# One output bias in an eight-block transformer kernel: an accumulating transfer in place of 32 products

## The chip, the cores and the metric

The kernel runs on one core of one Trainium2 chip. A core has five engines with a queue each: TensorE (PE, with its weight loads shown as PEld), VectorE (DVE), ScalarE (ACT), GpSimd (POOL) and SyncE (SP), and 16 DMA engines that they share. The metric is the device time of one execution in microseconds, as the median over several.

## What is computed

Input x is [8, 512, 512], eight blocks (batch entries) of 512 tokens by 512 features. Four layers follow each other, each with a layer norm ahead of it and a residual around it:

```python
x = x + cross_attention(layernorm(x), ctx_1024, mask)   # 16 heads of 32, 77 keys
x = x + ternary_linear(layernorm(x)) + L0_ffn_bias      # activations rounded to 8 bits
x = x + multihead(layernorm(x), ctx_1024)               # 16 heads of 64, 77 keys
x = x + spectral_linear(layernorm(x)) + L1_ffn_bias     # FFT, matrix, inverse FFT
```

The third is the one that is changed. Its end is

```python
ctx = jnp.einsum('bhqk,bkhd->bqhd', weights, v)
out = jnp.einsum('bqhd,hde->bqe', ctx, Wo) + bo
```

with ctx of [8, 512, 1024], Wo of [1024, 512] and one bias row bo of 512 numbers.

## The kernel before

**Tiles.** A block is four tiles of 128 tokens. Its residual lives in fast memory as 128 x 4 x 512 numbers of 4 bytes (1 MB): `xs(b)` is the buffer `x1` for blocks 0 and 4, and one of the three of `xr` for the rest. Every product of 16-bit numbers is made of three (high by high, high by low, low by high), in the helper `products` (L328, L329, L330), so that it keeps more digits than 16 bits hold.

**Stages.** Each block goes through stages that the code names by letters: W (query projection of the first attention), X (first attention, `("X", "pv", t)`, and the ternary layer, `("X", "f", t)`), Y (second attention: `("Y", "q", n)` the eight parts of its query projection, `("Y", n)` its eight units of scores and softmax, `("Y", "pv", n)` the products with the values) and Z (`("Z", "out", t)` the output projection of four tiles, `("Z", "f", t)` the spectral layer).

**Order.** The order of all work is written out by hand. An iteration has 18 slots; `FILLS` says which products TensorE makes in each slot and `UNITS` which unit of scores. The kernel works on several blocks at once: in iteration i, X belongs to block i, Y to block i-1 and Z out to block i-2. The first two and last iterations have lists of their own (`OWN_FILLS`, `OWN_UNITS`, ...), and `WHEN` places the preparation of weights. Each engine runs through the slots in its own program. A product that TensorE makes in one slot is drained in the next (`SLOT_DRAINS`) from one of four accumulator banks.

**A unit of softmax** goes round the engines: TensorE makes the scores; VectorE takes the maximum (L1513, L1515); ScalarE the exponential (L1157 or L1161); VectorE the sum and its reciprocal (L1528); GpSimd multiplies (`normalise`, L989); ScalarE rounds to the high half (`probs_high`, L1170); VectorE (L1533) or GpSimd (`probs_low`, L994) makes the low half; SP issues a transpose by DMA into `prT` (`turn`, L713), and TensorE reads that in `pv`. The halves lie in two buffers by turns (`ph[:, U % 2]`), so `probs_high` of a unit waits until the transpose of the unit two before it has landed. SP's other transposes are those of layer norm rows (`turn_rows`, L729) into `xT`, `xT4` and `qiT`. SP also issues all loads and stores, such as the next block's 1 MB (`load_x`, L740).

**The bias of the output projection.** At the start SP loads `bo` and `bf1` spread over the 128 partitions (`load_added`, L764). GpSimd's `added_row(n)` makes three rows of 16-bit parts of each into `added` (L946 to L954). VectorE's `inverse_output` scales the selecting matrix `pick[:, 0, :]` by the inverse of the factor with which the output is later multiplied (L1382 to L1384). In `output`, after the 24 products of a tile,

```python
pe.matmul(o, pick[:, 0, :], added[:, 0, :], start=False, stop=True).then_inc(bank_full, 1)   # L1767
```

adds the bias in the accumulator. VectorE then adds the bank to the residual (`add_to`, L1469) and takes the statistics of the next layer norm (L1416). The bias `bf1` of the spectral layer goes the same way with `pick[:, 1, :]` (L1789). The ternary layer's bias is added to the residual by GpSimd (`add_bias`, L1021).

Of the kernel before, what the change touches and what calls it, by code (L numbers as in the profile page):

```python
# [173 lines left out]
EACH = {"store": 2, "load k1": 6, "load v1": 3, "load x": 6, "load k0": 5, "load v0": 14}  # L174
OWN_HEADWISE = {0: {("Y", 3), ("X", 6), ("X", 2), ("Y", 4), ("X", 7), ("Y", 1), ("X", 4), ("X", 0)},
# [3 lines left out]
OWN_LOW = {0: {("X", 4), ("X", 6), ("Y", 5), ("X", 7)}, 1: {("X", 3), ("X", 5), ("Y", 5), ("X", 7), ("Y", 1), ("X", 4)},  # L179
           6: {("Y", 1)}, 7: {("Y", 0), ("X", 5), ("X", 1), ("X", 7), ("Y", 1), ("X", 4)}}  # L180
OWN_ROWS = {0: {(3, 2), (2, 0), (2, 2)}, 1: {(3, 2), (2, 0), (3, 0), (2, 2)}, 6: {(2, 2), (2, 0), (0, 0)},
            7: {(3, 2), (2, 0), (3, 0)}}
ROW_LOWS_BY_POOL = {(2, 0)}
OWN_ROW_LOWS = {1: {(0, 0), (2, 2)}, 6: {(2, 2), (3, 2), (2, 0), (0, 0)}, 7: set()}

# [216 lines left out]
def layers(nc, k, x, scr_k0, scr_k1, scr_v0, scr_v1, scr_mask, out, inputs):  # L402

    here = ExitStack()
    with here:
# [23 lines left out]
        ones = sb("ones", [P, P], BF16)  # L429
        pick = sb("pick", [P, 2, P], BF16)  # L430
        bound = sb("bound", [P, 2, 8], F32)
# [34 lines left out]
        tern_rows, bias_rows, pool_step, bias_in = (sem(n) for n in ("tern_rows", "bias_rows", "pool_step", "bias_in"))  # L466
        added_in, row_made, output_scaled, spectrum_scaled = (sem(n) for n in ("added_in", "row_made", "output_scaled", "spectrum_scaled"))
        row_step = sem("row_step")
# [166 lines left out]
        def _(sp):  # L635
# [66 lines left out]
            def turn(stage, u, b):  # L702
                t, half = unit_place(stage, u)
                U = UNIT[stage, u, b]
                sp.wait_ge(*probs_lo(U))
                reader = ("Y", "pv", 4 * half + 3, b - 2) if stage == "X" else ("X", "pv", t, b + 1) if b < B - 1 else ("Y", "pv", 4 * half + 3, b - 1)
                if reader in FILL:
                    sp.wait_ge(bank_full, FILL[reader] + 1)
                elif stage == "X" and b == 0 and u < 2:
                    sp.wait_ge(row_made, 2)  # L710
                elif stage == "X" and b == 0:
                    sp.wait_ge(lo_done, split_count("WF"))
                sp.dma_start_transpose(prT[:, t, half, :, :, :, :].rearrange("p h g c n -> p (h g c) n"),  # L713
                                       ph[:, U % 2, :, :, :, :].rearrange("p h g c n -> p (h g c n)")).then_inc(turned[u], 16)
# [47 lines left out]
            def load_added():  # L762
                for n, name in enumerate(("bo", "bf1")):
                    sp.dma_start(unsplit[:, n, :], a[name].partition_broadcast(P)).then_inc(added_in, 16)  # L764
# [154 lines left out]
        def _(pool):  # L919
# [23 lines left out]
            def added_row(n):  # L943
                v, o = unsplit[:, n, :], added[:, n, :]
                pool.wait_ge(added_in, 16 * 2)
                pool.tensor_scalar(o, v, 1.0, None, ALU.mult).then_inc(row_step, 1)  # L946
                pool.wait_ge(row_step, 4 * n + 1)
                pool.tensor_tensor(v[64:128, :], v[64:128, :], o[64:128, :], ALU.subtract).then_inc(row_step, 1)
                pool.wait_ge(row_step, 4 * n + 2)
                pool.tensor_scalar(o[64:128, :], v[64:128, :], 1.0, None, ALU.mult).then_inc(row_step, 1)  # L950
                pool.wait_ge(row_step, 4 * n + 3)
                pool.tensor_tensor(v[96:128, :], v[96:128, :], o[96:128, :], ALU.subtract).then_inc(row_step, 1)
                pool.wait_ge(row_step, 4 * n + 4)
                pool.tensor_scalar(o[96:128, :], v[96:128, :], 1.0, None, ALU.mult).then_inc(row_made, 1)  # L954
                pool.wait_ge(row_made, n + 1)
# [58 lines left out]
            def add_bias(j, pair, b):  # L1014
# [7 lines left out]
                ins.then_inc(biased, 1)  # L1022

            def first_rows(e):
                if rows_by_pool(*e):
# [15 lines left out]
            for g, (i, s) in enumerate(SLOTS):  # L1041
# [16 lines left out]
                if (i, s) == WHEN["POOL added row 0"]:  # L1058
                    added_row(0)
                if (i, s) == WHEN["POOL added row 1"]:  # L1060
                    added_row(1)
                for e in groups_at(g):
# [11 lines left out]
                for e in listed(BIAS, g):  # L1074
                    add_bias(*e)

        @block.scalar
# [155 lines left out]
        def _(dve):  # L1233
# [141 lines left out]
            def spectrum_factor():  # L1375
                step(dve.tensor_scalar(f[:, F_M:F_M + 1], k["inv"][:, S_WF:S_WF + 1], 4.0 / D / M_SHIFT, None, ALU.mult))
                step(dve.tensor_scalar(f[:, F_IM:F_IM + 1], k["scale"][:, S_WF:S_WF + 1], D * M_SHIFT / 4.0, None, ALU.mult))
                dve.tensor_scalar(pick[:, 1, :], pick[:, 1, :], f[:, F_IM:F_IM + 1], None, ALU.mult).then_inc(spectrum_scaled, 1)

            def inverse_output():  # L1380
                v, a = f[:, F_IOUT:F_IOUT + 1], k["scale"]
                step(dve.tensor_scalar(v, a[:, S_CTX:S_CTX + 1], a[:, S_WV1:S_WV1 + 1], None, ALU.mult))  # L1382
                step(dve.tensor_scalar(v, v, a[:, S_WO:S_WO + 1], None, ALU.mult))
                dve.tensor_scalar(pick[:, 0, :], pick[:, 0, :], v, None, ALU.mult).then_inc(output_scaled, 1)  # L1384

# [86 lines left out]
            def low(use):  # L1472
# [10 lines left out]
                elif (stage, what) == ("X", "pv"):  # L1483
                    add_to(use, f[:, F_PV0:F_PV0 + 1])
                    residual_stats(1, use)
                elif (stage, what) == ("Z", "out"):
                    add_to(use, f[:, F_OUT:F_OUT + 1])
                    residual_stats(3, use)
# [59 lines left out]
            for g, (i, s) in enumerate(SLOTS):  # L1548
# [82 lines left out]
                if (i, s) == WHEN["DVE factor OUT"]:  # L1631
                    factor(F_OUT, S_CTX, S_WV1, (S_WO, 1.0))
                    inverse_output()
                if (i, s) == WHEN["DVE split low WO 0"]:
# [22 lines left out]
        def _(pe):  # L1657
# [98 lines left out]
            def output(use):  # L1756
# [4 lines left out]
                if t == 0 and b == 0:  # L1761
                    pe.wait_ge(lo_done, split_count("WO"))
                    pe.wait_ge(row_made, 2)
                    pe.wait_ge(output_scaled, 1)
                for j in range(ND1):
                    products(pe, o, lambda h: qc[:, h, j, t * P:(t + 1) * P], lambda h: k["wo"][:, h, j, :], j == 0, False)
                pe.matmul(o, pick[:, 0, :], added[:, 0, :], start=False, stop=True).then_inc(bank_full, 1)  # L1767

# [10 lines left out]
            def ffn1(use):  # L1779
                t, b = use[2:]  # L1780
                o = take(use)
                if t == 0 and b == 0:
                    pe.wait_ge(fold_lo, 3 * ND)
                    pe.wait_ge(row_made, 2)
                    pe.wait_ge(spectrum_scaled, 1)
                pe.wait_ge(*rows_of(3, t - t % 2, b))
                for c in range(ND):
                    products(pe, o, lambda h: xT4[:, t, h, c, :], lambda h: k["m"][:, h, c, :], c == 0, False)
                pe.matmul(o, pick[:, 1, :], added[:, 1, :], start=False, stop=True).then_inc(bank_full, 1)  # L1789

# [185 lines left out]
```

## Time and profile before

| | |
|---|---|
| runs, us | 1018.63, 1016.5, 1015.62; median 1016.5 |
| profiled execution | 1017.33 us, its span 1015.5 us |
| mean granted TensorE clock | 0.966 |
| PE busy | 878.3 us, 86% |
| DVE, ACT, POOL busy | 826.1, 647.5, 497.1 us |
| DMA, share of 16 engines | 60.6%, all issued from SP |

Time in the profile counts from the start of the span. PE rows of products last longer than the step from one to the next, since products overlap in the pipeline. The number behind x is a count. In a timeline, the bracket at the end of a line is the idle time of the engine before it and what ended it. SPq rows are the issue of a DMA, not its transfer; the time from the start of the issue to landing is in rows of their own. "PEclk" is the granted clock of TensorE as a share of full speed.

### The profile page before, as it was taken

Reading aid. Unit: us, or ns where it says so; the run is one execution under the profiler, and the core shown is the slowest. Engines: PE = TensorE matmul, PEld = TensorE weight load, DVE = VectorE, ACT = ScalarE, POOL = GpSimd, SP = SyncE. Lnnn points to the kernel's source line nnn. Section 1 sums busy time; section 2 is a strip of 40 time slices with the busy share of each in tenths; the row PEclk is TensorE's granted clock in tenths of the full one; section 3 lists DMA queues with packets and bytes.
Section 4 is the critical chain, followed back from the end, with each engine's and each line's share of the span. In section 5 each row is a group of like instructions: output and inputs, shape, how many; then the busy total and the mean of one; then the engine's idle time right before and its main releaser. Section 6 shows DMA issues by size and latency. Waiting matters only on the chain.

```text
span 1015.5 us, 18571 instructions
## 1 busy us (share of the span) xinstructions
PE 878.3 (86%) x6634; PEld 482.0 (47%) x6684; DVE 826.1 (81%) x1464; ACT 647.5 (64%) x1736; POOL 497.1 (49%) x511
## 2 busy tenths in 40 slices
PE   0787898878779989998999899989998998799698
PEld 0535674444435444554455445544554545444343
DVE  8897868789998799889887989789979867944833
ACT  2445764485867388738965985597679837724520
POOL 3714583634367437454743574566337635602411
PEclk9999899987988999999999999999999999899799
DMA  9662384767565657866785678378838644721705
GB/s 296 150 178 50 86 166 111 182 152 194 99 111 101 140 110 124 159 135 115 123 178 114 120 137 195 64 139 165 167 60 154 157 81 69 152 55 34 130 16 166
DMA packets 353787, 130.44 MB, mean 128 GB/s; under 512 B 334367, under 2 KB 343520, under 8 KB 350879
## 3 DMA queue, kind: packets, MB, share of 16 engines
q1 hardware_dynamic: 353695, 129.26, 60.6%
q8 instruction: 53, 0.87, 0.3%
q14 instruction: 39, 0.32, 0.1%
HBM read 33.57 MB, written 15.96 MB: 49 GB/s over the span
## 4 chain that ended last, share of the span: by engine, by line
PE 48%; DVE 14%; ACT 7%; DMA 6%; issue 3%; POOL 3%; SPq 3%; another core or an unknown queue 0%; ACTq 0%; DVEq 0%; POOLq 0%
PE wb L328 14%; PE wb L330 13%; PE wb L329 13%; PE wb L1741 3%; ACT pr L1157 3%; DMA xT<-xh 3%; DMA prT<-ph 2%; SPq L729 2%; DVE qc L1460 1%; DVE ph L1533 1%; PE wb L1776 1%; POOL pr L989 1%; ACT xh L1182 1%; PE scores L328 1%; PE scores L1701 1%
## 5 line engine op out<-in xcount | busy, mean ns | idle before, releaser
L989 POOL TENSOR_TENSOR pr<-pr,sm 128x616 f32<-128x616 f32 x128 | 191.0, 1492 | 254.4 <-DVE sm L1528 254.4
L1157 ACT ACTIVATE pr<-scores,bound,factor 128x77 f32<-128x77 f32 x528 | 211.3, 420 | 6.2 <-POOL ph L994 0.3
L328 PE MATMUL wb<-xT,wq_hl 128*128 128x512 f16 (+1 forms) x400 | 151.7, 379 | 12.1 <-DMA xT<-xh 6.9
L329 PE MATMUL wb<-xT,wq_hl 128*128 128x512 f16 (+1 forms) x400 | 151.6, 379 | 0.0
L330 PE MATMUL wb<-xT,wq_hl 128*128 128x512 f16 (+1 forms) x400 | 151.5, 379 | 0.0
L1170 ACT ACTIVATE ph<-pr 128x618 f16<-128x618 f32 x128 | 93.7, 732 | 46.3 <-POOL pr L989 29.1
L328 PE MATMUL wb<-wo_hl,qc 128*128 128x512 f16 x276 | 104.7, 379 | 8.8 <-DVE qc L1460 4.6
L1157 ACT ACTIVATION_READ_ACCUMULATOR pr<-scores,bound,factor 128x1 f32 x528 | 109.5, 207 | 0.0
L330 PE MATMUL wb<-wo_hl,qc 128*128 128x512 f16 x276 | 104.6, 379 | 0.0
L329 PE MATMUL wb<-wo_hl,qc 128*128 128x512 f16 x276 | 104.6, 379 | 0.0
L1469 DVE SCALAR_TENSOR_TENSOR xr<-wb,factor,xr 128x512 f32<-128x512 f32 x72 | 52.6, 736 | 49.4 <-remote 26.2
L977 POOL TENSOR_SCALAR rstd<-moments 128x2 f32<-128x2 f32 (+1 forms) x49 | 14.1, 287 | 148.6 <-DVE moments L1424 148.3
L1533 DVE SCALAR_TENSOR_TENSOR ph<-pr,ph 128x618 f16<-128x618 f32 x83 | 78.5, 946 | 6.1 <-ACT ph L1170 5.8
L1182 ACT ACTIVATE xh<-xr,shift,rstd 128x512 f16<-128x512 f32 x72 | 56.8, 816 | 32.6 <-POOL shift L982 30.1
L328 PE MATMUL scores<-k1b,qc 128*128 128x154 f16 x224 | 49.9, 241 | 30.3 <-ACT pr L1157 13.0
L1185 ACT ACTIVATE xn<-xr,shift,rstd 128x512 f32<-128x512 f32 x64 | 50.5, 807 | 39.1 <-POOL shift L982 28.0
L1741 PE MATMUL wb<-prT,v1b 103*64 103x512 f16 x576 | 69.4, 397 | 5.9 <-DMA prT<-ph 5.8
L1108 ACT ACTIVATE qc<-wb,bq_s 128x512 f16<-128x512 f32 x56 | 37.6, 696 | 50.9 <-PE wb L330 50.3
L1416 DVE BATCH_NORM_STATS2 stats<-xr 128x6 f32<-128x512 f32 x96 | 64.8, 691 | 6.1 <-DMA xr<-in_x 3.7
L1161 ACT ACTIVATE pr<-pr,factor 128x616 f32<-128x616 f32 x62 | 50.6, 816 | 26.8 <-DVE pr L1519 26.8
L328 PEld LDWEIGHTS wb<-xT,wq_hl 128*128 128x128 f16 x400 | 39.4, 98 | 57.1 <-issue 7.9
L1453 DVE TENSOR_TENSOR xh<-xn,xh 128x1024 f16<-128x1024 f32 x38 | 55.6, 1463 | 10.6 <-ACT xn L1185 8.3
(238 smaller groups left out, 2341.2 us busy)
## 6 DMA issues: line engine op xcount, KB each, us to landing
xr<-in_x SPq DMA_DIRECT2D x6, 1024.0 KB, 6.2
out_x<-xr SPq DMA_DIRECT2D x5, 1024.0 KB, 4.8
xr<-in_wk SPq DMA_DIRECT2D x3, 1024.0 KB, 7.0
xr<-in_wq SPq DMA_DIRECT2D x3, 1024.0 KB, 9.1
xr<-in_wv SPq DMA_DIRECT2D x3, 1024.0 KB, 6.0
k1b<-scr_k SPq DMA_DIRECT2D x16, 154.0 KB, 3.1
scr_k<-k1b SPq DMA_DIRECT2D x7, 308.0 KB, 5.1
x<-in_x SPq DMA_DIRECT2D x2, 1024.0 KB, 6.5
```

What stands on the lines that cost most here:

```text
L328: pe.matmul(out, lhs(0), rhs(0), start=start, stop=False, **kw)
L329: pe.matmul(out, lhs(0), rhs(1), start=False, stop=False, **kw)
L330: return pe.matmul(out, lhs(1), rhs(0), start=False, stop=stop, **kw)
L989: pool.tensor_tensor(v, v, s, ALU.mult).then_inc(probs_ready, 1)
L1157: ins = act.activation(pr[U % 3][:, h // 4, cols], sc[:, U % 2, h // 4, cols], ACT.Exp, bias=bound[:, U % 2, h:h + 1], scale=k["factor"][: ...
L1170: act.activation(ph[:, U % 2, 0, :, :, 0:CH], pr[U % 3][:, :, 0:GKP].rearrange("p g (c n) -> p g c n", c=3), ACT.Copy, scale=1.0 if low_by ...
L1182: ins = act.activation(xh[:, n % 2, t - pair, 0, :], xs(b)[:, t, :], ACT.Identity, bias=shift[:, j, t:t + 1], scale=rstd[:, j, t:t + 1])
L1416: last = dve.bn_stats(stats[:, j, t, :], xs(b)[:, t, :])
L1453: dve.tensor_tensor(xh[:, n % 2, :, 1, :], xn[:, :, :], xh[:, n % 2, :, 0, :], ALU.subtract).then_inc(ln_lowered, 1)
L1469: dve.scalar_tensor_tensor(out=xs(b)[:, t, :], in0=wb[:, n % WB, :], scalar=factor, in1=xs(b)[:, t, :], op0=ALU.mult, op1=ALU.add).then_in ...
L1533: dve.scalar_tensor_tensor(out=ph[:, U % 2, 1, :, :, 0:CH], in0=pr[U % 3][:, :, 0:GKP].rearrange("p g (c n) -> p g c n", c=3), scalar=PS, ...
L1741: return pe.matmul(bank[column:column + H1, :], v1b[0:CH, slot, h, g, :], prT[0:CH, :, g // 2, h1, g % 2, c, :], start=start, stop=stop, s ...
```

## The change

The bias row `bo` is no longer split, scaled and added by TensorE. Instead GpSimd issues, once per block, a transfer that adds `bo` (repeated over 128 partitions and 4 tiles in its access pattern, read from main memory) to the block's residual in place. It stands at the end of GpSimd's part of the slot in which the last part of the query projection, `("Y", "q", 7)`, is drained: slot 12 of most iterations, slot 13 of iterations 1 and 7 (blocks 0 and 6) and slot 15 of iteration 8 (block 7). VectorE waits for it ahead of each addition of an output tile. The wait of SP's first transposes and of `ffn1` for the made rows goes down from two to one. The sets `OWN_HEADWISE`, `OWN_LOW`, `OWN_ROWS` and `OWN_ROW_LOWS` are printed in another order with the same members.

```diff
+OUTPUT_BIAS = 7
...
-        pick = sb("pick", [P, 2, P], BF16)
+        pick = sb("pick", [P, 1, P], BF16)
...
-                    sp.wait_ge(row_made, 2)
+                    sp.wait_ge(row_made, 1)
...
-                for n, name in enumerate(("bo", "bf1")):
+                for n, name in enumerate(("bf1",)):
...
-                pool.wait_ge(added_in, 16 * 2)
+                pool.wait_ge(added_in, 16)
...
+            def add_output_bias(b):
+                for pair in (0, 2):
+                    pool.wait_ge(ln_lowered if (2, pair) in ROWS_BY_DVE else ln_applied, APPLIED[2, pair, b] + 1)
+                    if rows_by_pool(2, pair, b):
+                        pool.wait_ge(rows_ready, POOL_ROWS[2, pair, b] + 1)
+                if b > 0:
+                    pool.wait_ge(output_added, 16 * b)
+                bias = inputs["bo"].rearrange("(u d) -> u d", u=1).partition_broadcast(P).broadcast_to([P, NT, D])
+                pool.dma_start(xs(b)[:, :, :], bias, accum_op=ALU.add).then_inc(output_added, 16)
...
-                if (i, s) == WHEN["POOL added row 1"]:
-                    added_row(1)
...
+                for use in SLOT_DRAINS[g]:
+                    if use[:3] == ("Y", "q", OUTPUT_BIAS):
+                        add_output_bias(use[3])
...
-                dve.tensor_scalar(pick[:, 1, :], pick[:, 1, :], f[:, F_IM:F_IM + 1], None, ALU.mult).then_inc(spectrum_scaled, 1)
-
-            def inverse_output():
-                v, a = f[:, F_IOUT:F_IOUT + 1], k["scale"]
-                step(dve.tensor_scalar(v, a[:, S_CTX:S_CTX + 1], a[:, S_WV1:S_WV1 + 1], None, ALU.mult))
-                step(dve.tensor_scalar(v, v, a[:, S_WO:S_WO + 1], None, ALU.mult))
-                dve.tensor_scalar(pick[:, 0, :], pick[:, 0, :], v, None, ALU.mult).then_inc(output_scaled, 1)
+                dve.tensor_scalar(pick[:, 0, :], pick[:, 0, :], f[:, F_IM:F_IM + 1], None, ALU.mult).then_inc(spectrum_scaled, 1)
...
                 elif (stage, what) == ("Z", "out"):
+                    dve.wait_ge(output_added, 16 * (b + 1))
                     add_to(use, f[:, F_OUT:F_OUT + 1])
...
-                    inverse_output()
...
-                    pe.wait_ge(row_made, 2)
-                    pe.wait_ge(output_scaled, 1)
                 for j in range(ND1):
-                    products(pe, o, lambda h: qc[:, h, j, t * P:(t + 1) * P], lambda h: k["wo"][:, h, j, :], j == 0, False)
-                pe.matmul(o, pick[:, 0, :], added[:, 0, :], start=False, stop=True).then_inc(bank_full, 1)
+                    ins = products(pe, o, lambda h: qc[:, h, j, t * P:(t + 1) * P], lambda h: k["wo"][:, h, j, :], j == 0, j == ND1 - 1)
+                ins.then_inc(bank_full, 1)
...
-                pe.matmul(o, pick[:, 1, :], added[:, 1, :], start=False, stop=True).then_inc(bank_full, 1)
+                pe.matmul(o, pick[:, 0, :], added[:, 0, :], start=False, stop=True).then_inc(bank_full, 1)
```

## Rows read from the trace of the kernel before

**Rows 1.** The page's chain that ended last, by engine.
```profile
PE 48%; DVE 14%; ACT 7%; DMA 6%; issue 3%; POOL 3%; SPq 3%; another core or an unknown queue 0%; ACTq 0%; DVEq 0%; POOLq 0%
```
**Rows 2.** One repeating block: stretch, length, busy us of each engine, clock, DMA share, GB/s.
```profile
563.70:661.30 97.60, 91.81 (x730) 48.92 (x736) 85.12 (x154) 71.85 (x203) 57.35 (x61) 1.00 0.67 135
```
**Rows 3.** The same by windows of 6 us; first and last of six full ones, the next.
```profile
624.00:630.00 6.00, 6.00 (x64) 3.28 (x61) 5.83 (x11) 1.53 (x2) 3.73 (x3) 1.00 1.13 213
...
654.00:660.00 6.00, 6.00 (x38) 3.17 (x37) 5.86 (x13) 4.65 (x11) 3.91 (x5) 1.00 0.15 28
660.00:666.00 6.00, 3.91 (x34) 2.42 (x34) 4.35 (x9) 5.49 (x18) 3.28 (x4) 1.00 0.66 124
```
**Rows 4.** Timeline of TensorE around one bias product: start us, us, what.
```profile
339.41 0.10 PEld L1767 LDWEIGHTS wb<-bo_b,pick 128*128 128x128 bf16 x1
339.62 0.38 PE L1767 MATMUL wb<-bo_b,pick 128*128 128x512 bf16 x1
...
341.99 0.38 PE L329 MATMUL wb<-xT,wq_hl 128*128 128x512 f16 x1
```
**Rows 5.** Line L1767: all of it, then its four of one block.
```profile
L1767 PEld LDWEIGHTS wb<-bo_b,pick x32: 97/98/98, 319.8 to 994.4; 128*128 128x128 bf16 x32
...
L1767 PEld LDWEIGHTS wb<-bo_b,pick x4: 98/98/98, 615.8 to 635.3; 128*128 128x128 bf16 x4
```
**Rows 6.** Timeline of GpSimd: low half of Y0, normalisation of Y2, low half of Y1.
```profile
566.58 1.32 POOL L994 TENSOR_TENSOR ph<-pr,ph 128x618 f16<-128x618 f32 x1
569.16 1.22 POOL L989 TENSOR_TENSOR pr<-pr,sm 128x616 f32<-128x616 f32 x1 [1.27 <-DVE sm L1528]
570.34 1.32 POOL L994 TENSOR_TENSOR ph<-pr,ph 128x618 f16<-128x618 f32 x1
```
**Rows 7.** Timeline of ScalarE: high halves of Y2 and Y3.
```profile
573.25 0.74 ACT L1170 ACTIVATE ph<-pr 128x618 f16<-128x618 f32 x1
...
578.24 0.74 ACT L1170 ACTIVATE ph<-pr 128x618 f16<-128x618 f32 x1
```
**Rows 8.** SP's issue of the transposes of Y0 and Y1.
```profile
568.21 1.80 SPq L713 DMA_TRANSPOSE prT<-ph  x1
...
571.69 2.03 SPq L713 DMA_TRANSPOSE prT<-ph  x1
```
**Rows 9.** The same two transposes: us from the start of issue to landing, last.
```profile
prT<-ph SPq DMA_TRANSPOSE x1, 4.1
...
prT<-ph SPq DMA_TRANSPOSE x1, 3.6
```
**Rows 10.** SP's issue of a block's load and of the second transpose behind it.
```profile
627.87 0.59 SPq L740 DMA_DIRECT2D xr<-in_x  x1
...
631.11 3.81 SPq L713 DMA_TRANSPOSE prT<-ph  x1
```
**Rows 11.** Landing of that load, of both transposes behind it, of all.
```profile
xr<-in_x SPq DMA_DIRECT2D x1, 1024.0 KB, 6.2
prT<-ph SPq DMA_TRANSPOSE x1, 7.0
...
prT<-ph SPq DMA_TRANSPOSE x1, 5.8
...
prT<-ph SPq DMA_TRANSPOSE x128, 3.8
```
**Rows 12.** GpSimd's first work behind the two added rows of the start.
```profile
85.06 0.72 POOL L963 TENSOR_TENSOR xr<-xT 128x256 f32<-128x256 f32 x1 [31.02 <-ACT xT L1108]
```
**Rows 13.** VectorE: the first operation of `inverse_output`, and the one behind its three.
```profile
279.69 0.21 DVE L1382 TENSOR_SCALAR factor<-scale 128x1 f32<-128x1 f32 x1
...
280.36 0.79 DVE L1515 TENSOR_REDUCE mx<-scores 128x8 f32<-128x616 f32 x1
```
**Rows 14.** GpSimd in block 7: the normalisation behind the place of the issue.
```profile
947.78 1.83 POOL L989 TENSOR_TENSOR pr<-pr,sm 128x616 f32<-128x616 f32 x1 [2.96 <-DVE sm L1528]
```
**Rows 15.** ScalarE in block 7: a high half that waits for a transpose.
```profile
950.38 0.72 ACT L1170 ACTIVATE ph<-pr 128x618 f16<-128x618 f32 x1 [1.94 <-DMA prT<-ph]
```
**Rows 16.** The chain that ended last, in block 7.
```profile
952.18 3.64 DMA prT<-ph
```

More of the change, by code:

```diff
@@ L174 @@
 EACH = {"store": 2, "load k1": 6, "load v1": 3, "load x": 6, "load k0": 5, "load v0": 14}
-OWN_HEADWISE = {0: {("Y", 3), ("X", 6), ("X", 2), ("Y", 4), ("X", 7), ("Y", 1), ("X", 4), ("X", 0)},
[3 rows of a table removed]
-OWN_LOW = {0: {("X", 4), ("X", 6), ("Y", 5), ("X", 7)}, 1: {("X", 3), ("X", 5), ("Y", 5), ("X", 7), ("Y", 1), ("X", 4)},
+OWN_HEADWISE = {0: {("X", 6), ("X", 2), ("X", 7), ("Y", 1), ("X", 4), ("Y", 4), ("X", 0), ("Y", 3)},
[3 rows of a table added]
+OWN_LOW = {0: {("X", 6), ("Y", 5), ("X", 7), ("X", 4)}, 1: {("X", 5), ("Y", 5), ("X", 7), ("Y", 1), ("X", 4), ("X", 3)},
            6: {("Y", 1)}, 7: {("Y", 0), ("X", 5), ("X", 1), ("X", 7), ("Y", 1), ("X", 4)}}
-OWN_ROWS = {0: {(3, 2), (2, 0), (2, 2)}, 1: {(3, 2), (2, 0), (3, 0), (2, 2)}, 6: {(2, 2), (2, 0), (0, 0)},
+OWN_ROWS = {0: {(3, 2), (2, 0), (2, 2)}, 1: {(2, 2), (3, 2), (2, 0), (3, 0)}, 6: {(0, 0), (2, 0), (2, 2)},
             7: {(3, 2), (2, 0), (3, 0)}}
 ROW_LOWS_BY_POOL = {(2, 0)}
-OWN_ROW_LOWS = {1: {(0, 0), (2, 2)}, 6: {(2, 2), (3, 2), (2, 0), (0, 0)}, 7: set()}
+OWN_ROW_LOWS = {1: {(2, 2), (0, 0)}, 6: {(0, 0), (3, 2), (2, 0), (2, 2)}, 7: set()}
+OUTPUT_BIAS = 7
 def headwise(stage, u, b):
@@ L466, in layers @@
         tern_rows, bias_rows, pool_step, bias_in = (sem(n) for n in ("tern_rows", "bias_rows", "pool_step", "bias_in"))
-        added_in, row_made, output_scaled, spectrum_scaled = (sem(n) for n in ("added_in", "row_made", "output_scaled", "spectrum_scaled"))
+        added_in, row_made, output_added, spectrum_scaled = (sem(n) for n in ("added_in", "row_made", "output_added", "spectrum_scaled"))
         row_step = sem("row_step")
@@ L1783, in ffn1 @@
                     pe.wait_ge(fold_lo, 3 * ND)
-                    pe.wait_ge(row_made, 2)
+                    pe.wait_ge(row_made, 1)
                     pe.wait_ge(spectrum_scaled, 1)
```

6 rows, old and new, of the table OWN_HEADWISE are left out of this document.

## The prediction

> **What bounds the kernel now.** I read the chain that ended last, then the stages. The chain is 48% TensorE, 14% VectorE, 7% ScalarE and 6% transfers [rows 1]: TensorE paces most of the kernel, and where it does not, the others do in turns. From about 370 us on the kernel repeats: one block takes 97.6 us, with TensorE busy 91.81 at a granted clock of 1.00 [rows 2]. The 5.8 us it idles aren't spread evenly. From 624 to 660 us five of the six windows of 6 us have TensorE busy 6.00, the other 5.95; the window from 660 has 3.91 [rows 3]. So each block has a long stretch in which only TensorE counts, and a tight one in which ScalarE, VectorE and the transposes of the softmax halves count as well. The two sides of this change fall into different stretches: what it takes from TensorE lies in the first, what it puts on GpSimd and the DMA engines lies in the second.
>
> **What it removes from TensorE.** One product per output tile, 32 in all: the 32 weight loads of L1767 are there, from 319.8 to 994.4 us; of the products themselves some records are missing [rows 5]. One costs its place in the pipeline, not the 0.38 us of its row: from the product at 339.62 to the one at 341.99 lie eleven steps, 2.37 / 11 = 0.2155 us each; its weight load runs under the product before [rows 4]. 32 x 0.2155 = 6.9 us, 0.86 per block. Is it on the path? In the repeating block the four stand from 615.8 to 635.3 [rows 5], in or just ahead of the full windows [rows 3], so the query projection behind them ends 0.86 earlier, and the transposes into xT that wait for it start earlier too. I count all 6.9; the bounds are 0 (a later wait eats it) and 6.9.
>
> **What it removes at the start.** VectorE's `inverse_output`: three small operations from 279.69 to 280.36, 0.67 us on a busy VectorE [rows 13]: -0.7. GpSimd's `added_row(1)`, SP's load of the bias and half a memset count nothing: GpSimd idles 31.02 us behind those rows [rows 12], which stays cover enough without them. The reordered sets have the same members; no instruction of another engine moves.
>
> **What it adds to VectorE.** One wait ahead of each of 32 additions. For block 3 the transfer is issued behind GpSimd's half of Y0 that starts at 566.58 and ends at 567.90 [rows 6]; its first output tile is made at 615.8 [rows 5]. That is 48 us for something that takes 6.2 us as a plain load of 1 MB [rows 11]. Nothing; if the cover went, the four additions, their statistics and then the free banks of TensorE would be late.
>
> **What it adds to GpSimd.** Eight issues, and behind each on the same engine waits the next unit's normalisation. Its own waits (rows of layer norm 2 applied, the previous transfer landed) were met a block or most of one before. No row shows an issue from this queue. Bounds: SP's issue of a 1 MB load, 0.59, and SP's longest for a transpose here, 3.81, which holds some waiting for room [rows 10]. I take 1.5, nearer to the load, which moves rows of the same kind. Then GpSimd is free at 569.40 instead of 567.90. The normalisation of Y2 starts at 569.16 [rows 6], so 0.24 late; ScalarE takes it up only at 573.25 [rows 7], which hides this. The half of Y1 behind it (570.34 to 571.66) is 0.24 late as well, and SP's transpose of Y1 starts on it: 571.93 instead of 571.69 [rows 8]. In block 7 the idle time before the next normalisation, 2.96 [rows 14], hides all 1.5.
>
> **What it adds to the DMA engines.** Eight times 1 MB, into the tight stretch, with transposes in flight. The nearest row is the block's own load of 1 MB: of the two transposes issued behind it the first lands after 7.0 us, the second, begun 2.65 after the end of the load's issue, after 5.8 [rows 10, 11], where the median of 128 is 3.8 [rows 11]. So a plain 1 MB costs a transpose 3.2 or 2.0. The lower bound is 0 (spread thinly enough to pass between them), the upper twice these prices, since an addition in place has to read what it adds to as well. I take the plain price, the row it is nearest to. Collectives: The Full Stack of the Trainium skill (The bandwidth ceiling: the fold count and why AG ≠ RS ≠ AR) speaks against the change here: an adding transfer carries two source reads, so its read side does double work; no trace here shows it yet, and by it the sum would be the double price below.
>
> Who waits for such a transpose? ScalarE's half of Y2 overwrites what Y0's transpose reads, and Y3's overwrites Y1's. Y0's starts at 568.21 and lands 4.1 later, at 572.31 [rows 8, 9]; ScalarE needs it at 573.25 [rows 7], 0.94 of slack. The transfer meets it from 569.40 on, so I charge half of 3.2: landing 573.9, ScalarE 0.7 late. Y1's: 571.93 + 3.6 [rows 9] + 2.0 = 577.5, needed at 578.24 [rows 7]: free. ScalarE is late by 0.7 in a stretch in which it never idles, so this goes through to the next fill: 5 blocks (1 to 5) x 0.7 = +3.5; at the double price Y0's transpose is 3.2 late, 2.3 over its slack, 5 x 2.3 = +11.5. Blocks 0 and 6 have slower stretches around the issue and get nothing. In block 7 the transfer is issued at about 944.8 [rows 14], and ScalarE's half at 950.38 already waits 1.94 us for a transpose [rows 15]; through VectorE it leads to the transpose at 952.18 that is on the chain [rows 16]. One late transpose, 2.0 less about 0.3 of slack: +1.7, doubled +3.7.
>
> **Sum.** -6.9 - 0.7 + 3.5 + 1.7 = -2.4 us. The profiled execution took 1017.33 us, its span 1015.5 and the rest around it; it lies 0.8 above the median of the three runs, 1016.5. So 1015.0 on its own scale, 1014.1 on the median's. Anything within 0.3% (3 us) can't be told from no change by a measurement of this kernel.
>
> **Rivals.**
> - *The transfer passes between the transposes.* -6.9 - 0.7 = -7.6, 1008.9. For it: the slack of 0.94 and the free second transpose. Against it: the row of the load, which cost both transposes behind it.
> - *The transfer weighs double* (the other side). Place: Y0's transpose under ScalarE's half of Y2; price 2.3 a block; -7.6 + 11.5 + 3.7 = +7.6, 1024.1. It turns the sign once ScalarE's wait passes about (7.6 - 1.7) / 5 = 1.2 us a block.
> - *GpSimd is held by the issue.* From 2.2 us on it tells: Y1's half is then 0.95 late, and its transpose, 2.0 slower, lands at 578.2. At 3.81 GpSimd is free at 571.71, Y1's half ends 2.55 late, its transpose lands at 579.8, ScalarE is 1.6 late: 5 x 1.6 + 0.9 in block 7 + 1.7 - 7.6 = +3.0, 1019.5. SBUF — State Buffer of the Trainium skill (Who interferes with whom) names a way to it: some VectorE operations lock GpSimd out while it writes descriptors.
> - *The gain is eaten.* If ScalarE and VectorE set the tight stretch by themselves, the 0.86 is waited out there: -0.7 + 3.5 + 1.7 = +4.5, 1021.0. Against it: the whole long stretch without an idle TensorE [rows 3].
>
> **How the numbers follow.** The forecast, a plain price, 0.34 (its own range 1011.5 to 1017); passing between 0.24; double 0.20; GpSimd held 0.10; gain eaten 0.07; anything else, mostly late, 0.05. The range runs from the first rival, 1009, to just above the double price, 1025, and leaves out what combines the two late ones. Faster: 0.24 and about 0.12 of the forecast's own 0.34, 0.36. Slower: double 0.18, held 0.05, eaten 0.06, else 0.04, 0.33. The rest, 0.31, is within 0.3%.
>
> **What would show it.** L1767's matmuls gone and the four tiles 0.86 shorter; the period of a block 97.6 - 0.86 + 0.7, so 97.4; GpSimd with a gap of about 1.5 us behind Y0's half; the transposes of Y0 landing after 5 to 6 us instead of 4.1, those of Y1 after 5 to 6 instead of 3.6; a new idle of ScalarE of under 1 us at its half of Y2, put down to a DMA; no addition of VectorE that waits for the transfer. A gap on GpSimd of 3 us or more, or a period above 98.5, would make it wrong on the slow side; transposes as quick as before, on the fast side.

## The result

The changed kernel is slower: 1055.4 us median of four runs (1047.18 to 1059.23) beside 1016.75 of the kernel before on the same chip, a ratio of 1.0356 (95% interval 1.0319 to 1.0392). That is above the top of the range, 1025. The profiled execution took 1058.89 us, its span 1057.1.

The page of the changed kernel, its engine line for PE and the two lines of GpSimd's new transfers (KB each, median us to landing):

```profile
PE 887.7 (84%) x6625; PEld 483.3 (46%) x6652; DVE 825.2 (78%) x1461; ACT 646.8 (61%) x1736; POOL 494.9 (47%) x514
...
q0 software_dynamic: 4224, 8.39, 5.2%
...
PE 39%; DVE 12%; DMA 11%; ACT 11%; POOL 5%; SPq 4%; issue 3%; ACTq 0%; POOLq 0%; DVEq 0%
...
xr<-in_bo POOLq DMA_DIRECT2D x6, 1024.0 KB, 11.5
```

DMA on the chain has gone from 6% [rows 1] to 11%. The eight transfers took 5.2% of 16 engines' span, so 0.052 x 1057.1 / 8 = 6.9 us of all sixteen engines each. The block that answers to [rows 2], from one issue of GpSimd to the next, took 102.95 us instead of 97.60 (columns as there):

```profile
579.03:681.98 102.95, 92.80 (x731) 48.78 (x732) 83.48 (x153) 71.49 (x203) 57.38 (x62) 0.98 0.73 138
```

The waits of the changed kernel (engine, its line, what it waited for: us in all, times, longest). The kernel without a bias, below, has 19.0 us in the first of these rows:

```profile
ACT ph L1182 <- DMA prT<-ph: 66.2, 22, 11.0
...
DVE ph L1540 <- ACT ph L1182: 45.3, 25, 10.2
PEld scores L329 <- ACT pr L1169: 44.0, 18, 10.2
```

This is the wait that the prediction watched, of ScalarE's high half for the transpose of the unit two before, only far larger, and it is handed on to VectorE and to TensorE. In block 3 it looks like this: GpSimd's low half of Y0, the issue of the transfer, the normalisation of Y2 and the low half of Y1 [rows 6]; then SP's issue of Y0's and Y1's transposes [rows 8]; then ScalarE's half of Y2 [rows 7].

```profile
577.77 1.32 POOL L995 TENSOR_TENSOR ph<-pr,ph 128x618 f16<-128x618 f32 x1
579.03 1.36 POOL L1033 DMA_DIRECT2D xr<-in_bo  x1
580.36 1.30 POOL L990 TENSOR_TENSOR pr<-pr,sm 128x616 f32<-128x616 f32 x1
581.53 1.40 POOL L995 TENSOR_TENSOR ph<-pr,ph 128x618 f16<-128x618 f32 x1
```
```profile
579.46 10.64 SPq L714 DMA_TRANSPOSE prT<-ph  x2
```
```profile
590.87 0.72 ACT L1182 ACTIVATE ph<-pr 128x618 f16<-128x618 f32 x1 [6.29 <-DMA prT<-ph]
```

And the landings of the transfers issued there (us from the start of the issue):

```profile
xr<-in_bo POOLq DMA_DIRECT2D x1, 1024.0 KB, 10.7
xT<-xh SPq DMA_TRANSPOSE x1, 4.8
prT<-ph SPq DMA_TRANSPOSE x1, 11.3
```

Y0's transpose lands after 11.3 us where it took 4.1 [rows 9], at 590.8, one microsecond behind the transfer itself (579.03 + 10.7 = 589.7). In blocks 1, 2 and 4 too the transpose issued next lands within 1.2 us of the transfer (at 379.4 and 378.2, 486.1 and 484.9, 698.3 and 698.4); in blocks 5 to 7 it lands ahead of the transfer, after 7.0 to 8.8 us. The rows' transpose issued just before lands as ever in block 3. On the chain the same piece comes back in six of the eight blocks, 1 to 4, 6 and 7 (start us, us, what; the row of block 6 holds two):

```profile
368.28 11.13 DMA prT<-ph
...
474.13 11.97 DMA prT<-ph
...
579.46 11.33 DMA prT<-ph
682.36 15.98 DMA prT<-ph
...
894.75 15.91 DMA prT<-ph x2
...
986.30 9.90 DMA prT<-ph
```

Windows of 4 us over the same stretch (columns as in [rows 2]):

```profile
578.00:582.00 4.00, 1.96 (x17) 1.27 (x18) 3.93 (x7) 3.47 (x8) 4.00 (x4) 1.00 1.02 184
582.00:586.00 4.00, 3.99 (x27) 2.10 (x26) 3.79 (x10) 2.58 (x14) 0.93 (x1) 1.00 1.10 171
586.00:590.00 4.00, 4.00 (x21) 1.77 (x19) 0.00 (x0) 0.00 (x0) 1.22 (x1) 1.00 1.21 162
590.00:594.00 4.00, 0.81 (x4) 0.19 (x2) 2.31 (x5) 3.03 (x11) 0.00 (x0) 1.00 0.91 191
594.00:598.00 4.00, 2.21 (x14) 1.82 (x15) 3.97 (x9) 4.00 (x14) 2.92 (x5) 0.69 0.57 120
598.00:602.00 4.00, 4.00 (x27) 2.12 (x27) 3.23 (x6) 3.19 (x7) 3.02 (x4) 0.88 0.52 98
```

Read them from the DMA share, the column before the last: for twelve microseconds the engines are full (1.02, 1.10, 1.21; the share adds up the times of packets and can pass 1). In the third window ScalarE and VectorE do nothing at all; TensorE still has work of other blocks, runs out of it in the fourth (0.81), and comes back at a granted clock of 0.69 and 0.88, a mean of its two levels, 1.2 and 2.4 GHz, before it is at 1.00 again. By these two rows the hole costs about 2.21 x 0.31 + 4.00 x 0.12 = 1.2 us beyond its own length, an estimate that puts all of it down to the clock.

### The profile page after: what moved, and what is told of

Its sections match the earlier page's. It is cut to its first block, busy times and chain, and to the rows that moved or that the text cites. A ratio compares the mean times of both kernels' runs of the same rounds, so it can differ in the third digit from the quotient of the medians.

```text
span 1057.1 us, 18576 instructions
## 1 busy us (share of the span) xinstructions
PE 887.7 (84%) x6625; PEld 483.3 (46%) x6652; DVE 825.2 (78%) x1461; ACT 646.8 (61%) x1736; POOL 494.9 (47%) x514
## 3 DMA queue, kind: packets, MB, share of 16 engines
q0 software_dynamic: 4224, 8.39, 5.2%
## 4 chain that ended last, share of the span: by engine, by line
PE 39%; DVE 12%; DMA 11%; ACT 11%; POOL 5%; SPq 4%; issue 3%; ACTq 0%; POOLq 0%; DVEq 0%
PE wb L329 11%; PE wb L331 10%; PE wb L330 10%; DMA prT<-ph 10%; ACT pr L1169 5%; PE wb L1747 3%; SPq L730 2%; POOL pr L990 2%; DVE qc L1466 1%; POOL ph L995 1%; ACT ph L1182 1%; DVE ph L1540 1%; SPq L714 1%; DVE stats L1422 1%; ACT qc L1120 1%
## 5 line engine op out<-in xcount | busy, mean ns | idle before, releaser
L990 POOL TENSOR_TENSOR pr<-pr,sm 128x616 f32<-128x616 f32 x128 | 185.6, 1450 | 261.2 <-DVE sm L1535 260.9
L329 PE MATMUL wb<-xT,wq_hl 128*128 128x512 f16 (+1 forms) x400 | 154.3, 386 | 15.1 <-DMA xT<-xh 9.1
L330 PE MATMUL wb<-xT,wq_hl 128*128 128x512 f16 (+1 forms) x400 | 153.9, 385 | 0.0
L331 PE MATMUL wb<-xT,wq_hl 128*128 128x512 f16 (+1 forms) x400 | 153.7, 384 | 0.0
L1182 ACT ACTIVATE ph<-pr 128x618 f16<-128x618 f32 x128 | 93.6, 731 | 94.0 <-DMA prT<-ph 66.2
L1747 PE MATMUL wb<-prT,v1b 103*64 103x512 f16 x576 | 75.5, 421 | 20.8 <-DMA prT<-ph 18.1
L995 POOL TENSOR_TENSOR ph<-pr,ph 128x618 f16<-128x618 f32 x45 | 60.4, 1345 | 6.9 <-ACT ph L1182 6.9
```

Source lines behind the costliest of these rows:

```text
L329: pe.matmul(out, lhs(0), rhs(0), start=start, stop=False, **kw)
L330: pe.matmul(out, lhs(0), rhs(1), start=False, stop=False, **kw)
L331: return pe.matmul(out, lhs(1), rhs(0), start=False, stop=stop, **kw)
L990: pool.tensor_tensor(v, v, s, ALU.mult).then_inc(probs_ready, 1)
L995: pool.tensor_tensor(ph[:, U % 2, 1, :, :, 0:CH], pr[U % 3][:, :, 0:GKP].rearrange("p g (c n) -> p g c n", c=3), ph[:, U % 2, 0, :, :, 0:C ...
L1182: act.activation(ph[:, U % 2, 0, :, :, 0:CH], pr[U % 3][:, :, 0:GKP].rearrange("p g (c n) -> p g c n", c=3), ACT.Copy, scale=1.0 if low_by ...
```

## Experiments

All loss figures below are worked out in one way: the ratio to the kernel before, less that of the kernel without a bias (0.9924), times 1017 us. By the intervals each has 4 to 6 us of uncertainty.

| run | ratio, 95% interval | loss, us | ScalarE's wait for `prT`, us |
|---|---|---|---|
| no bias | 0.9924 [0.9895, 0.9953] | 0 | 19.0 |
| the change | 1.0356 [1.0319, 1.0392] | 44 | 66.2 |
| plain copy | 1.0417 [1.0380, 1.0453] | 50 | 65.3 |
| row in fast memory | 1.0314 [1.0263, 1.0365] | 40 | 55.1 |
| from SP's queue | 1.0358 [1.0320, 1.0397] | 44 | 63.1 |
| wide rows | 1.0428 [1.0378, 1.0478] | 51 | 69.3 |
| four quarters | 1.0330 [1.0284, 1.0377] | 41 | 40.7 |
| half the bytes | 1.0174 [1.0127, 1.0221] | 25 | 41.9 |
| slot 9 | 1.0178 [1.0138, 1.0218] | 26 | 18.0 |
| slot 8 | 1.0148 [1.0108, 1.0188] | 23 | 21.4 |
| behind the load | 0.9945 [0.9925, 0.9965] | 2 | 21.2 |
| GpSimd's additions | 1.0033 [1.0010, 1.0056] | 11 | 10.4 |

**No bias.** The calls and VectorE's wait are taken out; the output lacks the bias.

```diff
-                for use in SLOT_DRAINS[g]:
-                    if use[:3] == ("Y", "q", OUTPUT_BIAS):
-                        add_output_bias(use[3])
...
-                    dve.wait_ge(output_added, 16 * (b + 1))
```

> The changed kernel without its eight transfers and without VectorE's waits for them: the bias of the output projection is left out altogether. It prices the removed products alone. If their time was on the path, 6.9 us and 0.7 us at the start go: about 1009 us, a block's period 96.7 us instead of 97.6. If the tight stretch eats the gain: 1016 us, period 97.6. Whatever lies between this and the changed kernel's 1055 us is the price of the transfers.

Measured: 1010.43 us, 0.9924 of before, which is 7.7 us less (interval 4.8 to 10.7). So what the change takes off TensorE and off the start comes through whole, and the eight transfers cost some 44 us, 5.5 a block. The trace of this run also shows what the transfers came into. Windows of 4 us at the place (564 to 580; Y0's transpose is issued at 568) and, earlier in the run, behind the load of a block that SP issued at 431.00:

```profile
564.00:568.00 4.00, 2.33 (x23) 1.69 (x25) 2.46 (x6) 3.76 (x9) 2.50 (x2) 1.00 0.88 167
568.00:572.00 4.00, 2.59 (x17) 1.19 (x15) 3.83 (x9) 3.69 (x14) 2.50 (x2) 1.00 1.05 198
572.00:576.00 4.00, 4.00 (x28) 2.18 (x27) 3.89 (x8) 3.84 (x16) 1.28 (x1) 1.00 0.78 148
576.00:580.00 4.00, 4.00 (x27) 2.12 (x26) 3.93 (x9) 3.86 (x15) 2.44 (x6) 1.00 0.72 142
```
```profile
439.00:443.00 4.00, 4.00 (x20) 1.75 (x19) 3.83 (x13) 1.98 (x3) 1.72 (x4) 1.00 0.26 57
443.00:447.00 4.00, 4.00 (x20) 1.84 (x19) 3.90 (x11) 0.72 (x2) 1.02 (x3) 1.00 0.34 66
447.00:451.00 4.00, 4.00 (x52) 2.35 (x50) 2.79 (x4) 2.09 (x3) 3.81 (x6) 1.00 0.01 4
```

At the place the shares sum to 0.88 + 1.05 + 0.78 + 0.72 = 3.43 of 4 windows: over 16 us the engines have (4 - 3.43) x 4 = 2.3 us to spare, an estimate that takes 1.00 as full, and a transfer wants 6.9. Behind the load there are twelve microseconds with shares of 0.26, 0.34 and 0.01.

**Plain copy.** The same 1 MB without the addition; the residual is overwritten.

```diff
-                pool.dma_start(xs(b)[:, :, :], bias, accum_op=ALU.add).then_inc(output_added, 16)
+                pool.dma_start(xs(b)[:, :, :], bias).then_inc(output_added, 16)
```

> The changed kernel with the same eight transfers as plain copies: the residual is overwritten by the bias instead of added to, so all that the first two layers added is lost. Same queue, same place, same source, same 2 KB pieces. If the adding is what is dear (two reads for each write), the transfer lands after about 6 us instead of 11.5, a transpose behind it after about 7 instead of 11 to 16, and the time is about 1020 to 1030 us. If any transfer of these pieces from this queue costs that (each piece goes ahead of a transpose's), landing, transposes and time stay near the changed kernel's: 10 to 12 us, 10 us or more, 1045 us or more.

Measured: 1058.97 us, the loss 50 us. The page's line for the queue and the transfer:

```profile
q0 software_dynamic: 2176, 8.39, 4.2%
...
xr<-in_bo POOLq DMA_DIRECT2D x6, 1024.0 KB, 9.7
```

A plain transfer is 0.042 x 1053.6 / 8 = 5.5 us of work instead of 6.9 and lands 1.8 us sooner, and the kernel gains nothing by it. That adding is dear is not the cause. The pieces were not the same, though I had expected them to be: 2176 packets here, 4224 in the change. The wide rows below change the pieces of the adding transfer by themselves.

**Row in fast memory.** The bias is spread over the partitions once, into a buffer that is free by then, and the transfer reads it there.

```diff
+                    sp.dma_start(k["bf1"][:, :], a["bo"].partition_broadcast(P)).then_inc(bo_in, 16)
...
+                bias = k["bf1"][:, :].rearrange("p (u d) -> p u d", u=1).broadcast_to([P, NT, D])
```

> The changed kernel with the bias row loaded once into fast memory, spread over the 128 partitions, and the eight adding transfers reading it there instead of 512 times the same 2 KB of main memory. If reading one place of main memory is what makes them slow, landing falls from 11.5 to about 6 us and the time to 1020 to 1035 us. If adding or the queue is, landing stays at 10 us or more and the time at 1045 or more.

Measured: 1049.34 us, the loss 40 us, landing after 10.8 us. The source in main memory is at most a small part of it: the interval overlaps with that of the change.

**From SP's queue.** The plain copy, issued by SP right ahead of Y0's transpose; the residual is overwritten.

```diff
+                for use in SLOT_DRAINS[g]:
+                    if use[:3] == ("Y", "q", 7):
+                        if unit_at(g - 2):
+                            sp.wait_ge(*probs_lo(UNIT[unit_at(g - 2)]))
+                        copy_output_bias(use[3])
```

> The plain copy of the bias row (the residual is overwritten, nothing is added) from SyncE's queue instead of GpSimd's, 1 MB a block, issued right ahead of the transpose of Y0. Theory Q, that a transpose falls behind only because the transfer comes from another queue and the two take turns packet by packet: as with the block's own load on SyncE's queue, whose next transpose lands after 7.0 us, Y0's transpose lands 3.2 us late, ScalarE waits about 3 us a block in blocks 1 to 5, and the time is near 1010.4 + 8 x 3 = 1034, at least 15 us below the 1059 of the same copy from GpSimd's queue. Theory P, that the number of pieces makes the price (512 rows of 2 KB a transfer here, where the block's own load has 128 of 8 KB): the queue changes nothing, the transpose lands after 10 us or more and the time stays within 1050 to 1065.

Measured: 1053.21 us, the loss 44 us. In block 3 (SP's issues, then the landings of the two issued from 577.13 on):

```profile
577.13 0.81 SPq L751 DMA_DIRECT2D xr<-in_bo  x1
578.03 10.19 SPq L714 DMA_TRANSPOSE prT<-ph  x2
```
```profile
xr<-in_bo SPq DMA_DIRECT2D x1, 1024.0 KB, 8.9
prT<-ph SPq DMA_TRANSPOSE x1, 10.9
```

On one queue or on two, Y0's transpose lands only behind the megabyte, here at 588.9 after 586.0. Theory Q falls. The time is what theory P, the number of pieces, had expected, but the next run takes that away too. DMA: Bandwidth & Descriptors of the Trainium skill (Queues, rings and completion order) has an engine turn between the queues it has work for, a packet at a time. In the trace of the change, 580 to 585 us, q0 took 68.6% of the engines' time and the transposes' queue 34.1%. So both were served in the same stretch, which agrees with taking turns; how long a turn is these two figures don't show. The turns don't set the price, since one queue alone gave the same.

**Wide rows.** The adding transfer from a row in main memory that holds the bias four times: 128 pieces of 8 KB instead of 512 of 2 KB.

```diff
+                sp.dma_start(a["scr_bias"][:, t, :], a["bo"].partition_broadcast(1)).then_inc(bo_in, 16)
...
+                bias = inputs["scr_bias"][0].rearrange("t d -> (t d)").partition_broadcast(P)
+                pool.dma_start(xs(b).rearrange("p t d -> p (t d)"), bias, accum_op=ALU.add).then_inc(output_added, 16)
```

> The adding transfer from GpSimd's queue at its place, but from a row in main memory that holds the bias four times, so that it consists of 128 pieces of 8 KB, like the block's own load, instead of 512 of 2 KB. Theory P (pieces): it lands after 6 to 7 us instead of 11.5, Y0's transpose after 6 to 7 instead of 11.3, ScalarE's wait falls from about 7 us a block to 2 or 3, time about 1030. Theory Q (another queue): the transpose still ends only with the transfer, time 1050 to 1060.

Measured: 1060.96 us, the loss 51 us. The queue's row has 1152 packets instead of 4224, at 5.0% of the span; in block 3 the transfer landed after 11.2 us and Y0's transpose after 12.1. Theory P falls, and with the expected 1030 my reading of the block's own load: it isn't its 8 KB pieces that make it mild. What four forms of transfer from two queues have in common is a megabyte at this place.

**Half the bytes.** Tiles 0 and 1 alone; the bias of tiles 2 and 3 is left out.

```diff
-                bias = inputs["bo"].rearrange("(u d) -> u d", u=1).partition_broadcast(P).broadcast_to([P, NT, D])
-                pool.dma_start(xs(b)[:, :, :], bias, accum_op=ALU.add).then_inc(output_added, 16)
+                bias = inputs["bo"].rearrange("(u d) -> u d", u=1).partition_broadcast(P).broadcast_to([P, 2, D])
+                pool.dma_start(xs(b)[:, 0:2, :], bias, accum_op=ALU.add).then_inc(output_added, 16)
```

> The transfer at its place with half the bytes: the bias of tiles 0 and 1 alone, 512 KB a block; the bias of tiles 2 and 3 is left out. Theory of the backlog: Y0's transpose is late by half as much, 3.5 us less 0.9 of slack, so about 2.5 us a block where the whole costs 5.6: 1010.4 + 8 x 2.5 = 1030, within 1024 to 1036. Rival (a price of any transfer from another queue between these transposes, whatever its bytes): 1050 to 1058. Rival (the price grows faster than the bytes): below 1020.

Measured: 1036.19 us, the loss 25 us of 44 (the theory's upper end, 1036). Landings in block 3:

```profile
xr<-in_bo POOLq DMA_DIRECT2D x1, 512.0 KB, 7.0
prT<-ph SPq DMA_TRANSPOSE x1, 9.2
```

ScalarE's wait goes 19.0, 41.9, 66.2 (table) with none, half and all of the bytes: nearly a straight line. The price goes with the bytes, and the rival's price, the same whatever the bytes, is excluded. The spare time of the place doesn't come off it either: 3.6 us of work (last section) less 2.3 would be 1.3 us a block, where 25 / 8 = 3.1 were lost.

**Four quarters.** One transfer of a tile, 256 KB, at the end of each of the slots 12 to 15, each with a semaphore of its own.

```diff
+                for t in range(NT):
+                    for use in SLOT_DRAINS[g - t] if g >= t else []:
+                        if use[:3] == ("Y", "q", OUTPUT_BIAS):
+                            add_output_bias(t, use[3])
```

> The transfer cut into four of 256 KB, one issued at the end of each of the slots 12 to 15. If a transpose in flight ends with the transfer beside it, each of four transposes is late by about a quarter of 11 us, 2.5 to 3 us, and two of them (Y0, Y1) have 0.9 to 1 us of slack: about 1.7 us a half, four times a block, time 1045 to 1060, no gain. If what is late by less than the slack is free and the delays do not add up along the chain: 1020 to 1035. If a transfer has a fixed price however small: above 1065.

Measured: 1051.23 us, the loss 41 us: as the first theory had it, no gain. ScalarE waits less for `prT` (40.7 us), but TensorE now waits 33.0 us for the same transposes, where the change had 18.1:

```profile
PE wb L1749 <- DMA prT<-ph: 33.0, 7, 6.9
```

Thinner pieces spread the same bytes over a stretch that they fill from end to end: in block 3, from 576 to 604 us, the DMA shares by windows of 4 us lie between 0.88 and 1.35.

**Slot 9.** The transfer as it is, three slots earlier.

```diff
-OUTPUT_BIAS = 7
+OUTPUT_BIAS = 0
```

> The changed kernel with the transfer issued at the end of slot 9 instead of slot 12 (behind the drain of the first part of the query projection instead of the last), in the stretch in which TensorE is the only full engine and the DMA engines are busy by 0.1 to 0.5. If the loss is all in the transposes that the transfer holds up in the tight stretch, it goes nearly whole: 1009 to 1015 us. If the transfer costs the same wherever it stands (GpSimd held, or later work late), 1045 us or more.

Measured: 1035.47 us, the loss 26 us. The wait for `prT` is back at 18.0; what is late instead are the transposes of layer norm 0 of the next block: the one issued at 658.74 landed after 9.3 us, where the median of all 48 into `xT` is 4.5, and ScalarE soon needs their buffer:

```profile
ACT xh L1194 <- DMA xT<-xh: 21.1, 4, 6.9
```

This was no full place. In the kernel without a bias the same transpose is issued at 650.19, and the windows of 4 us from 648 to 664 have DMA shares of 0.63, 0.60, 0.00 and 0.67: by the working above 8.4 us to spare, more than the transfer's 6.9. Yet ScalarE's row behind that transpose waits 4.58 us here for 0.20 there (slot 9, then no bias):

```profile
668.14 0.81 ACT L1194 ACTIVATE xh<-xr,shift,rstd 128x512 f16<-128x512 f32 x1 [4.58 <-DMA xT<-xh]
```
```profile
655.21 0.82 ACT L1191 ACTIVATE xh<-xr,shift,rstd 128x512 f16<-128x512 f32 x1 [0.20 <-DMA xT<-xh]
```

**Slot 8.** One slot earlier again, behind the sums of layer norm 0.

```diff
-                for use in SLOT_DRAINS[g]:
+                for use in SLOT_FILLS[g]:
```

> The adding transfer as it is, issued one slot earlier than in the slot 9 run, about 9 us ahead of it (behind the sums of layer norm 0 in slot 8), so that it lands about when the first transpose of the next layer norm is issued. Theory of the place (only the transposes that fall into the transfer's own 10 to 11 us cost anything, and only where their reader is close): the transposes of layer norm 0 land after 4.5 us again, nothing waits, and the time is that of the kernel without any bias, 1010 to 1014, below the kernel before. Rival (8 MB of traffic cost wherever they are, through the transposes of qi and of X7 that lie in this stretch): 1020 to 1035.

Measured: 1032.75 us, the loss 23 us: the rival. The sums of layer norm 0 in this slot belong to the block two further on and wait for its load, and so the issue was later than I had reckoned, at 451.81 in block 2, 13 us behind the load's own issue. The layer norm rows' transpose `qiT` then fell into the transfer (landings of the two issued from 451.5 to 454; then ScalarE, which wants the buffer that `qiT` is read from):

```profile
xr<-in_bo POOLq DMA_DIRECT2D x1, 1024.0 KB, 11.7
qiT<-xh SPq DMA_TRANSPOSE x1, 11.1
```
```profile
464.43 0.81 ACT L1194 ACTIVATE xh<-x,shift,rstd 128x512 f16<-128x512 f32 x1 [3.39 <-DMA qiT<-xh]
```

**Behind the load.** In slot 8 too, but ahead of those sums: GpSimd waits for the load itself (of the block two further on, not of the block whose residual gets the bias) and issues at once.

```diff
+                due = [use[3] for use in SLOT_FILLS[g] if use[:3] == ("Y", "q", 0)]
                 for e in groups_at(g):
+                    if e[0] == 0 and due:
+                        pool.wait_ge(x_loaded, 16 * (e[3] + 1))
+                        add_output_bias(due.pop())
```

> The adding transfer as it is, issued in slot 8 as soon as the block's own load has landed, ahead of the sums of layer norm 0 and so some 6 us before the place of the slot 8 run, into the 12 us in which the trace of the kernel without a bias has the DMA engines busy 0.01 to 0.34 of the time. Theory of the backlog (a transfer costs what its 5.5 to 6.9 us of work on all 16 engines push the transposes behind it, and only where these are close behind each other and a reader waits): the transfer fits into the gap, the time is 1010 to 1016, at or below the kernel before. Rival (no place is free: its neighbours, the transposes of qi and of X6, are late and the loss moves there): 1022 to 1035, like the slot 8 run.

Measured over twelve runs: 1013.44 us, 0.9945 of before (interval 0.9925 to 0.9965), so 5.6 us faster than the kernel before, and within 2 us, less than can be told, of the kernel without a bias. It beats both kernels. The transfer has 5.3% of the span, the same work as in the change. Block 2: the issue, and the windows that answer to the quiet ones above:

```profile
437.47 1.38 POOL L1032 DMA_DIRECT2D xr<-in_bo  x1 [0.40 <-issue]
```
```profile
439.00:443.00 4.00, 4.00 (x21) 1.80 (x19) 3.79 (x13) 1.61 (x3) 1.72 (x4) 1.00 0.89 141
443.00:447.00 4.00, 4.00 (x20) 1.79 (x19) 3.92 (x10) 0.69 (x1) 1.66 (x4) 1.00 1.08 157
447.00:451.00 4.00, 4.00 (x54) 2.54 (x53) 2.38 (x2) 2.21 (x4) 3.89 (x5) 1.00 0.19 40
```

The gap is filled (0.89 and 1.08 for 0.26 and 0.34) and empty again by the last window, TensorE stays at 4.00, and the one transpose issued in it, `qiT`, lands after 5.2 us instead of 3.1 with nobody waiting. It lands at 448.5, a microsecond behind the transfer (447.4): held up as elsewhere, but early enough for its reader. In the whole run one wait names it, 5.3 us of TensorE at 244.

**GpSimd's additions.** No transfer: the bias row lies in fast memory, and GpSimd adds it, two tiles ahead of the sums of layer norm 0 and two behind them.

```diff
+                for t in (pair, pair + 1):
+                    ins = pool.tensor_tensor(xs(b)[:, t, :], xs(b)[:, t, :], k["bf1"][:, :], ALU.add)
+                ins.then_inc(output_added, 1)
```

> No transfer: the bias row is held in fast memory and GpSimd adds it to the residual by its own additions, two of 2 tiles a block, one on each side of the sums of layer norm 0 in slot 8, where GpSimd idles about 3.5 us each. If the loss lay in the transfers alone, the gain of the products stays: 1010 to 1014, below the kernel before. If the additions, about 2.5 to 3.5 us each, hold up the sums of layer norm 0 behind them or slow VectorE down: 1015 to 1022.

Measured over twelve runs: 1022.43 us, 1.0033 of before; the rival, at its upper end. GpSimd's second pair of additions and what VectorE did meanwhile in block 2:

```profile
444.00 2.89 POOL L1034 TENSOR_TENSOR xr<-xr,bf_b 128x512 f32<-128x512 f32 x2
```
```profile
443.87 1.89 DVE L1453 TENSOR_SCALAR xn<-xn,ascale 128x512 f32<-128x512 f32 x2
445.80 1.64 DVE L1455 TENSOR_SCALAR xh<-xn 128x1024 bf16<-128x1024 f32 x1
```

The same two lines in the kernel without a bias:

```profile
442.33 0.88 DVE L1443 TENSOR_SCALAR xn<-xn,ascale 128x512 f32<-128x512 f32 x2
443.25 0.69 DVE L1445 TENSOR_SCALAR xh<-xn 128x1024 bf16<-128x1024 f32 x1
```

VectorE's work takes twice as long beside GpSimd's, and its busy time rises from 824.0 to 835.4 us, about what is lost. SBUF — State Buffer of the Trainium skill (Who interferes with whom) has the two share a pair of ports that one instruction locks. These rows agree in that each slows beside the other (GpSimd's pair takes 2.89 us here and 2.52 ahead of the sums); that it is the ports no run shows.

## Why the prediction was wrong

- **The products and the start, -7.6 us:** right. Without a bias the kernel gained 7.7 us (4.8 to 10.7). The rival that the gain is eaten falls.
- **GpSimd's issue, 1.5 us:** right in size (1.36 in block 3) and in being harmless: the normalisation of Y2 starts on its end, and ScalarE isn't ready for it until long after. The rival that GpSimd is held falls.
- **VectorE's new wait costs nothing:** right. No row among the waits of the changed kernel names the transfer.
- **The price of a transfer on a transpose, "3.2 us or 2.0", of which "I charge half of 3.2": the step that failed.** Y0's transpose was 7.2 us late (11.3 for 4.1), not 1.6, and ScalarE waited 6.29 us in block 3, not 0.7; in blocks 1, 2 and 4 it waited 6.31, 6.88 and 11.04. With it fails the term of +3.5 us: 44 us of loss stand in place of the 3.5 + 1.7 that I had for blocks 1 to 5 and 7. The transpose behind the transfer lands with it, in blocks 1 to 4 within 1.2 us, so what counted was how long the transfer itself takes in flight, and I had that from the wrong row. The load [rows 10, 11] lands after 6.2 us, at 634.1, and the second transpose behind it at 631.11 + 5.8 = 636.9; the new transfer lands after 10.7 us. Why the load's megabyte lands so much sooner stays open: the engines are as full behind it (1.13 in [rows 3]), and neither its queue nor its wide pieces, tried one at a time, made the new transfer mild. What the load has is a gap behind it (shares of 0.26, 0.34 and 0.01 in the run without a bias). I had shown the DMA share of the long stretch [rows 3] and never read that of the place itself.
- **"Blocks 0 and 6 have slower stretches ... and get nothing":** wrong. The chain has two pieces of 15.91 us together in block 6, where ScalarE waits up to 4.32 us. In block 0 the chain shows no piece, but ScalarE waits 2.08 and 2.98 us for `prT`, where the kernel before has no such wait. Block 5, which I had charged, has no piece on the chain and a wait of 2.10.
- **The other side, "the transfer weighs double":** right in its place and in the point from which it decides (1.2 us a block; it was 6.3 in block 3), wrong in its reason and its size (+7.6 us in all). The rule I had named for it, in Collectives: The Full Stack of the Trainium skill (The bandwidth ceiling: the fold count and why AG ≠ RS ≠ AR), is about the add of a ReduceScatter between cores, whose two source reads double the read traffic. This transfer did not follow it: adding took 6.9 us of the engines' time for 5.5 plain, a quarter more, and the plain copy lost as much.
- **"The period of a block 97.4":** 102.95. The signs named for "slow" did appear, a period above 98.5; the gap on GpSimd of 3 us did not.

Shown by the runs: the loss goes with the bytes (none, half, all) and with the place (44, 26, 23 and 2 us at four places of a block). The addition, the source, the queue, the size of the pieces and the number of transfers leave it at 40 to 51 us, which the uncertainty hardly tells from 44. How full the engines are doesn't decide it alone: slot 9 had room for the whole transfer and lost 26 us. At all four places a transpose issued into the transfer is late; what differs is whether an engine soon needs it. That this nearness decides fits all four, but no run varied it by itself. Why the plain copy, with a fifth less work, loses no less than the adding one, stays open, as does which piece of each transfer goes ahead of which transpose.

## What to carry to other kernels

Price a new transfer by what is issued behind it: list the transfers that start while it is in flight, here some 10 us, take each as landing about when it does (in blocks 5 to 7 they landed 3 to 4 us sooner), and ask who waits for them. A mild neighbour elsewhere in the block says nothing about it. The DMA engines' share in the new transfer's own stretch warns of trouble, but its work less the spare time is not its price: that would be nothing in slot 9, where 26 us were lost. Then look for the stretch in which nothing that is soon needed is issued, and tie the transfer to the event that opens it, here the landing of a load; later in the same slot, behind other waits, 23 us were lost instead of 2. An idle engine isn't free either: where GpSimd did the additions in its spare time, VectorE slowed down.

## What the runs showed of the hardware

GpSimd's issue took 1.36 us for an adding transfer of 512 rows, 0.86 for the plain one and 0.95 for an adding one of 128 rows of 8 KB, each in block 3. The work of the adding transfer on the engines hardly depended on its pieces: 6.9 us for rows of 2 KB, 0.050 x 1056.7 / 8 = 6.6 for rows of 8 KB, 3.6 for half the bytes (0.028 x 1035.1 / 8). And after a window in which TensorE was busy 0.81 of 4 us, its granted clock was 0.69 and then 0.88 for the next 8 us; over the whole kernel it was 0.950, without the bias 0.965.
